# Routed experts run on packed blocks of their chosen tokens instead of on all tokens

## The chip, the cores and the metric

One core of a Trainium2 chip runs the whole program in one launch. The metric is the device time of one execution in microseconds. TensorE (PE) multiplies, PEld is its weight load, VectorE is DVE, ScalarE ACT, GpSimd POOL, and SyncE (SP) issues most transfers.

## What is computed

The input is 32 sequences of 64 tokens with 128 features, 2048 rows. Four residual blocks follow each other, each on layer-normed rows: an attention over a context, a first mixture of experts, a layer of two attentions (context and itself) with a recurrence of 64 steps and a feed-forward, and a second mixture of experts. The change is in the first mixture:

```python
def _expert(x, wg, wu, wd):
    return jax.nn.silu(x @ wg) * (x @ wu) @ wd
shared_out = _expert(x, shared_gate, shared_up, shared_down)
probs = jax.nn.sigmoid(x @ Wr * routing_bias)
scores, idx = jax.lax.top_k(probs, 2)
scores = scores / scores.sum(-1, keepdims=True)
weights = zeros((t, 7)).at[arange(t)[:, None], idx].add(scores)
for e in range(7):
    combined = combined + _expert(xf, routed_gate[e], routed_up[e], routed_down[e]) * weights[:, e:e + 1]
return shared_out + combined
```

One shared expert works for every token, seven routed ones have a weight of zero for all but two experts of a token. An expert is 128 to 352 to 128 wide.

## The kernel before, in words

There are no tiles that a planner places: each engine has a program of its own, written out in its order, and semaphores join them. Rows lie in `X` as 16 tiles of 128 tokens; `xnT` holds the normed rows transposed.

**First attention** (`step0`, 16 steps, one tile each). GpSimd meanwhile adds results into `X` (L457) and splits the expert weights into a high and a low part (`wgP`, `wuP`, L481 and L483).

**First expert stage** (L755 to L827 on TensorE, L1218 on ScalarE, L1517 on VectorE). Four groups of 512 tokens; in each, 22 chunks of 128 hidden columns over all eight experts. A chunk is three products for the gate and three for the up part (L763: high by high, high by low, low by high, 512 columns each), a SiLU (L1221), and a multiplication (L1536). After an expert's chunks `down` multiplies back (L773, 12 products in 24 instructions for four tiles), and VectorE adds the result into `X` with the token's weight for that expert (L1529), which is zero for five of the seven. Routing (`route`, L1443) finds these weights in pieces between the multiplications. The rows of a finished group are normed for the next stage while the next group runs.

**Second attention** (`step1`, 32 steps, two for each tile, L829 on TensorE, L1239, L1559). Step m does the softmax of step m, the norm of m-2 and the head expansion `kexp` of m+2 (`front`, L1376) on VectorE. TensorE turns the probabilities, makes the next scores when the softmax is done, and projects three steps ahead. GpSimd copies each tile's columns (`kv_copy`, L503, and two more copies) in one fixed order, and each copy waits for a projection. For the last four tiles it also computes the root (`mean_of`, `variance_of`, three `refine_of`, 21 linked instructions) and the rows. 12 of the steps run in a loop with register addresses.

**Recurrence and second expert stage** follow from about 446 us. The latter already gathers its rows by GpSimd's indirect transfers (L565), with a table made by a chain of linked VectorE instructions (L1672 to L1706).

Instructions on one engine that depend on each other are linked by a semaphore of their own (`link`, `rlink`, `nlink`).

## Time and profile before

| | |
|---|---|
| median of 3 runs | 706.09 us (694.38 to 706.49) |
| profiled execution | 695.83 us, its span 693.9 us |
| PE, PEld busy | 651.7 us (94%), 550.2 us (79%) |
| DVE, ACT, POOL busy | 433.1 us (62%), 309.0 us (45%), 157.9 us (23%) |
| chain that ended last | PE 78%, DVE 12%, issue 4%, ACT 3% |
| its first lines | PE L763 16%, PE L773 12%, PE L975 7% |
| mean granted clock of TensorE | 0.972 |

Busy time is the share of the span in which an engine works; the chain is followed back from the last instruction to what released each step. A group's row ends with the idle time of its engine just before it and what ended that.

### The profile page before, as it was taken

What the parts mean: (1) busy time and instruction counts of PE and PEld (TensorE: products, weight loads), DVE (VectorE), ACT (ScalarE), POOL (GpSimd) and SP (SyncE); (2) the same over time, 40 slices, a digit from 0 to 9 for tenths busy, and PEclk for the clock granted to TensorE, in tenths of its full rate; (3) what the DMA queues carried; (4) which work ended last, traced back from release to release, by engine and by line L of the source; (5) the groups of instructions that cost most, each with busy time, mean ns of one, the idle gap of its engine ahead of it and who ended that gap; (6) DMA issues with size and microseconds to landing.
All of it is one profiled execution on the core that took longest, in us unless ns stands there. A gap on an engine that the chain in (4) does not pass through costs nothing.

```text
span 693.9 us, 16189 instructions
## 1 busy us (share of the span) xinstructions
PE 651.7 (94%) x6353; PEld 550.2 (79%) x6353; DVE 433.1 (62%) x1039; ACT 309.0 (45%) x853; POOL 157.9 (23%) x332
## 2 busy tenths in 40 slices
PE   6899899999999999988899999899999999998995
PEld 2688779888889888876677777689999999954784
DVE  5799758748756755679999999722333333353453
ACT  1799842323222222337788777632333333310320
POOL 3746630140000000013300001000003042304675
PEclk9999999999999999999999999985999999988998
DMA  6802000000000000023422210000000010041210
GB/s 197 270 18 71 7 2 1 1 1 1 1 1 1 1 0 1 1 59 101 98 60 74 66 37 4 2 1 1 1 16 16 10 24 12 12 100 34 63 58 29
DMA packets 30229, 25.25 MB, mean 36 GB/s; under 512 B 3903, under 2 KB 26817, under 8 KB 29906
## 3 DMA queue, kind: packets, MB, share of 16 engines
q1 hardware_dynamic: 28562, 21.17, 10.9%
q0 software_dynamic: 1600, 3.15, 1.5%
q8 instruction: 46, 0.75, 0.5%
q14 instruction: 21, 0.17, 0.1%
HBM read 19.59 MB, written 5.51 MB: 36 GB/s over the span
## 4 chain that ended last, share of the span: by engine, by line
PE 78%; DVE 12%; issue 4%; ACT 3%; DMA 1%; POOL 0%; POOLq 0%; DVEq 0%; SPq 0%
PE SC L763 16%; PE PT L773 12%; PE SC L975 7%; PE MI L669 5%; PE PT L659 5%; PE SC L650 3%; PE SC L1078 3%; PE SC L937 2%; PE SC L888 2%; PE PT L943 2%; DVE mx L1396 2%; DVE kexp L1376 2%; DVE sc L1393 2%; PE PJ L632 2%; PE SC L893 2%
## 5 line engine op out<-in xcount | busy, mean ns | idle before, releaser
L1221 ACT ACTIVATE big<-SC 128x512 f32<-128x512 f32 x88 | 52.5, 598 | 145.2 <-PE SC L763 145.1
L773 PEld LDWEIGHTS PT<-wd,big 128*128 128x128 f32 (+1 forms) x768 | 90.2, 191 | 2.8 <-issue 0.4
L773 PE MATMUL PT<-wd,big 128*128 128x128 f32 (+1 forms) x768 | 90.7, 275 | 0.0
L1536 DVE TENSOR_TENSOR big<-SC,big 128x512 f32<-128x512 f32 (+1 forms) x88 | 60.5, 689 | 42.1 <-PE SC L763 32.7
L763 PE MATMUL SC<-xP,wgP 128*128 128x512 f32 x264 | 79.0, 408 | 1.0 <-DVE big L1539 0.5
L763 PE MATMUL SC<-xP,wuP 128*128 128x512 f32 x264 | 74.7, 391 | 0.0
L1626 DVE SCALAR_TENSOR_TENSOR ab<-th 128x64 f32<-128x64 f32 x64 | 14.7, 230 | 75.7 <-ACT th L1271 75.7
L763 PEld LDWEIGHTS SC<-xP,wuP 128*128 128x128 f32 x264 | 49.6, 188 | 10.9
L669 PEld LDWEIGHTS MI<-vblk,PTs 128*64 128x64 f32 x1536 | 49.0, 138 | 11.6 <-ACT oT L1160 2.8
L669 PE MATMUL MI<-vblk,PTs 128*64 128x18 f32 x1536 | 53.5, 212 | 4.6 <-ACT big L1165 1.7
L975 PE MATMUL SC<-Hall,lw 128*128 128x32 f32 x378 | 55.2, 285 | 1.3 <-DVE Hall L1633 1.2
L975 PEld LDWEIGHTS SC<-Hall,lw 128*128 128x128 f32 x378 | 50.2, 202 | 7.7 <-DVE Hall L1633 5.9
L1145 ACT ACTIVATE vblk<-PJ 64x64 f32<-64x64 f32 x192 | 42.7, 222 | 28.8 <-PE MI L669 15.2
L1155 ACT ACTIVATE PTs<-PT 128x512 f32<-128x512 f32 x96 | 52.2, 595 | 6.7 <-PE PT L659 5.6
L763 PEld LDWEIGHTS SC<-xP,wgP 128*128 128x128 f32 x264 | 46.1, 189 | 10.5 <-DVE big L1539 2.0
L1271 ACT ACTIVATE th<-SC 128x96 f32<-128x96 f32 x64 | 16.0, 250 | 85.9 <-PE SC L975 84.9
L659 PE MATMUL PT<-ident,sc 128*128 128x128 f32 x384 | 53.1, 282 | 0.6 <-ACT sc L1150 0.6
L1150 ACT ACTIVATE sc<-sc 128x1024 f32<-128x1024 f32 x48 | 50.9, 1060 | 0.6 <-DVE sc L1398 0.6
L1529 DVE SCALAR_TENSOR_TENSOR X<-PT,r,X 128x128 f32<-128x128 f32 x112 | 31.6, 345 | 25.0 <-PE PT L773 24.8
L659 PEld LDWEIGHTS PT<-ident,sc 128*128 128x128 f32 x384 | 41.8, 142 | 2.3 <-issue 0.8
L1385 DVE TENSOR_REDUCE mx<-SC 128x16 f32<-128x1024 f32 x32 | 39.0, 1220 | 4.1 <-PE SC L650 4.1
L1389 DVE TENSOR_TENSOR sc<-SC,mx 128x1024 f32<-128x1024 f32 x32 | 39.2, 1225 | 3.2
(281 smaller groups left out, 1233.5 us busy)
## 6 DMA issues: line engine op xcount, KB each, us to landing
kvs<-in_ctxT SPq DMA_DIRECT2D x32, 64.0 KB, 2.0
w1s<-in_e1w SPq DMA_DIRECT2D x8, 256.0 KB, 2.8
w2s<-in_e1w SPq DMA_DIRECT2D x8, 256.0 KB, 3.1
wg<-in_wg SPq DMA_DIRECT2D x1, 1408.0 KB, 6.1
wu<-in_wu SPq DMA_DIRECT2D x1, 1408.0 KB, 8.6
wd<-in_wd SPq DMA_DIRECT2D x2, 512.0 KB, 7.1
x_mid<-X SPq DMA_DIRECT2D x1, 1024.0 KB, 5.4
X<-x_mid SPq DMA_DIRECT2D x4, 256.0 KB, 4.7
```

Source lines behind the costliest of these rows:

```text
L659: last = pe.transpose(PT[:, h, c * P:c * P + P], sc[p][:, 8 * h + 2 * c:8 * h + 2 * c + 2, :], ident[:, :])
L669: last = pe.matmul(MI[S * b:S * b + S, 18 * c:18 * c + 18], PTs[p][:, c, S * b:S * b + S], vblk[v][:, c, b, :, :], start=True, stop=True)
L763: last = pe.matmul(bank, parts[a][:, o:o + P], xq[b], start=(j == 0), stop=(j == 2))
L773: last = pe.matmul(PT[:, e % 2, t * P:t * P + P], h[0:w, t * P:t * P + P], wd[0:w, e, c, :], start=(c == 0), stop=(c == 2))
L975: last = pe.matmul(gate_at(k, g)[:, j, :], lw[:, 2, w:w + P], h_old, start=False, stop=True, skip_group_check=True)
L1145: last = act.activation(vblk[v][64 * h:64 * h + 64, :, b, h, 0:DK], src[:, :, h, :], ACT.Copy)
L1150: act.activation(sc[p][:, :, :], sc[p][:, :, :], ACT.Exp).then_inc(s["exp_done"], 1)
L1155: act.activation(PTs[p][:, 4 * h:4 * h + 4, :], PT[:, h, :].rearrange("p (c t) -> p c t", c=4), ACT.Copy).then_inc(s["pt_copied"], 1)
L1221: act.activation(sg[a % 2], SC[:, a % 2, :], ACT.Silu).then_inc(s["silu_done"], 1)
L1385: dve.tensor_reduce(mx[p][:, :].rearrange("p (r j) -> p r j", r=RG), ps, AX.X, ALU.max).then_inc(s["max_done"], 1)
L1389: dve.tensor_tensor(t4, ps, mx[p][:, :].rearrange("p (r j) -> p r j", r=RG).unsqueeze(3).broadcast_to([P, RG, HR, S]), ALU.subtract).then_ ...
L1536: last = dve.tensor_tensor(hT[e % 2][0:w, c, :], SC[0:w, 2 + a % 2, :], sg[a % 2][0:w, :], ALU.mult)
```

## The change

The shared expert still runs for all tokens, three chunks and one `down` per group. The routed experts run in 38 blocks of 128 slots (`NB`), packed by expert, each expert's slots starting on a new block.

- All 16 tiles are normed and routed before the first block. VectorE picks the two best experts, TensorE ranks the tokens of each expert by 17 products with triangles and ones, VectorE turns ranks into slots, and 32 one-hot products give each slot's token. The normed rows and the weights are stored to memory (`x_rows`).
- For each block GpSimd fetches 128 rows of 135 values (`fetch_rows`), TensorE transposes them, ScalarE and VectorE split them into high and low, TensorE reads the block's expert from `ids` (`value_load`) and multiplies with weights at a register address, ScalarE and VectorE make the hidden rows, TensorE transposes and multiplies back, ScalarE scales by the slot's weight, and SP stores the block to `y_rows`.
- Groups 0 and 1 of the shared expert stand ahead of the blocks, 2 and 3 behind.
- When all blocks are stored, GpSimd gathers each token's two results by slot: for tiles 0 to 2 into a buffer that VectorE adds, for the others with an add into `X` (`add_first`, `add_second`), group by group in the second attention. VectorE takes the stats of a group at steps 1, 4, 7 and 11 (`filled`), GpSimd then makes its rows (`third_rows`), and they are transposed one at a time in `ROW_AT`.
- The steps of the second attention are written out instead of looped. GpSimd's scaling of the recurrence weights, the bias steps, the copy of `X` through memory and some loads move later in it. Six of the stats move into the first attention.

The core of the diff:

```diff
-QUAD = 4
-NCH = E0 * HID // P
-CHUNKS = [(4 * f + e, c) for f in range(E0 // QUAD) for e in range(QUAD) for c in range(3 if e < QUAD - 1 else 2)]
-LAST = {e: max(a for a, (x, _) in enumerate(CHUNKS) if x == e) for e in range(E0)}
+TOPK = 2
+NB = (TOPK * T + NR * (P - 1)) // P
+XR = D + NR
+RING_X, RING_Y = 7, 4
+WHOLE = 12582912.0
...
+ROW_AT = {3: 2, 4: 4, 5: 6, 6: 8, 7: 10, 8: 11, 9: 12, 10: 13, 11: 14, 12: 17, 13: 18, 14: 19, 15: 20}
+ROW_OF = {m: i for i, m in ROW_AT.items()}
+FILLED = [(0, 1), (1, 3), (3, 5), (5, 8), (8, 12), (12, NT)]
+STATS_AT = {1: 2, 4: 3, 7: 4, 11: 5}
...
+            for b in range(NB):
+                sp.wait_ge(s["y_kept"], b + 1)
+                sp.dma_start(y_rows[b * P:b * P + P, :], y_out[b % RING_Y]).then_inc(y_stored[b % RING_Y], 16)
...
+            for b in range(NB):
+                if b >= RING_X:
+                    pool.wait_ge(s["xt_done"], b - RING_X + 1)
+                    pool.wait_ge(s["w_ready"], b - RING_X + 1)
+                fetch_rows(b)
...
+            def add_y(c, group):
+                for i in range(*FILLED[group]):
+                    pool.indirect_dma_start(X[:, i, :], None, y_rows,
+                                            bass.IndirectOffsetOnAxis(ap=slots[:, c * NT + i:c * NT + i + 1], axis=0),
+                                            bounds_check=NB * P - 1, oob_is_err=True, compute_op=ALU.add
+                                            ).then_inc(y_fetched[group % 3], 16)
+
+            def add_first(group):
+                pool.wait_ge(s["acc_done"], 2 if group < 4 else GRP)
+                add_y(0, group)
+
+            def add_second(group):
+                lo, hi = FILLED[group]
+                pool.wait_ge(y_fetched[group % 3], y_before(group) + 16 * (hi - lo))
+                add_y(1, group)
...
+            def third_rows(group):
+                lo, hi = FILLED[group]
+                pool.wait_ge(s["ln_stats"], 2 * NT + hi)
+                mean_of(lo, hi)
+                variance_of(lo, hi)
+                for _ in range(3):
+                    refine_of(lo, hi)
+                for i in range(lo, hi):
+                    pool.tensor_scalar(XN3[i], X[:, i, :], mean[:, i:i + 1], rstd[:, i:i + 1],
...
             def kv_copy(i):
+                pool.wait_ge(s["row3_kept"], i + 1)
                 pool.wait_ge(s["proj_done"], NU0 + 2 * i)
...
+            for i in range(3):
+                for c in range(TOPK):
+                    fetch_y(c, i, y_in[:, 2 * i + c, :], 0 if i == 0 else 1)
+            add_first(2)
             kv_copy(0)
-            pool.wait_ge(s["down_done"], GRP * E0)
+            add_second(2)
+            pool.wait_ge(s["down_done"], GRP)
             pool.memset(bias_parts, 0.0)
             tile(0, 0)
-            pool.wait_ge(s["ln_stats"], 3 * NT)
-            mean_of(12, NT)
+            third_rows(2)
             tile(1, 1)
-            variance_of(12, NT)
-            refine_of(12, NT)
+            add_first(3)
             tile(2, 0)
-            refine_of(12, NT)
-            refine_of(12, NT)
+            add_second(3)
             tile(3, 1)
-            rows_of(xn_last, 12, 0, 4)
+            third_rows(3)
+            add_first(4)
+            tile(4, 0)
+            add_second(4)
+            tile(5, 1)
+            third_rows(4)
+            add_first(5)
+            tile(6, 0)
+            add_second(5)
+            tile(7, 1)
+            third_rows(5)
+            tile(8, 0)
...
-            for q in range(GRP):
-                wait(pe, s["x_split"], q)
-                xq = [part[:, q * 512:q * 512 + 512] for part in xP]
-
-                def product(bank, parts, o):
-
-                    pairs = ((0, 0), (0, 1), (1, 0))
-                    for j, (a, b) in enumerate(pairs):
-                        last = pe.matmul(bank, parts[a][:, o:o + P], xq[b], start=(j == 0), stop=(j == 2))
...
-                for a, (e, c) in enumerate(CHUNKS):
-
-                    wait(pe, s["h_done"], q * NCH + a - 1)
...
-                    product(SC[:, a % 2, :], wgP, a * P).then_inc(s["gate_done"], 1)
-                    product(SC[:, 2 + a % 2, :], wuP, a * P).then_inc(s["gu_done"], 1)
...
+            def block_in(b):
+
+                e = expert_of[b]
+                pe.wait_ge(s["x_hi"], b + 1)
+                wait(pe, s["hb_done"], b - 1)
+                for j, (x, w) in enumerate(((0, 0), (0, 1), (1, 0))):
+                    if j == 2:
+                        pe.wait_ge(s["x_lo"], b + 1)
+                    for u, parts in enumerate((wgP, wuP)):
+                        last = pe.matmul(SC[:, 2 * u + b % 2, 0:HID], xTB[x][b % 2],
+                                         parts[w][:, bass.ds(e * HID + HID, HID)], start=(j == 0), stop=(j == 2))
+                last.then_inc(s["bgu_done"], 1)
...
+            block_turned(0)
+            for k in range(NB + 2):
+                if k < NB:
+                    block_in(k)
+                if k + 1 < NB:
+                    expert_of[k + 1] = pe.value_load(ids[0:1, k + 1:k + 2], min_val=0, max_val=NR - 1)
+                    block_turned(k + 1)
+                if 1 <= k <= NB:
+                    block_h_turned(k - 1)
+                if k >= 2:
+                    block_out(k - 2)
+                if k == NB:
+                    pe.wait_ge(s["hb_done"], NB)
+                    shared_in(2, 0)
+                elif k == NB + 1:
+                    shared_in(2, 1)
+            shared_in(2, 2)
+            pe.wait_ge(s["y_kept"], NB)
+            shared_out(2)
+            shared_in(3, 0)
+            shared_in(3, 1)
+
+            def third_turned(i, at):
+
+                pe.wait_ge(s["row3_dve"], i + 1)
+                pe.transpose(MI[:, at:at + P], XN3[i], ident[:, :]).then_inc(s["row3_turned"], 1)
+            third_turned(0, 0)
...
+                if m in ROW_OF:
                     pe.wait_ge(s["kexp_ready"], n + 3)
+                    pe.wait_ge(s["row3_pool"], ROW_OF[m] - 2)
+                    pe.transpose(PJ[:, 384:512], XN3[ROW_OF[m]], ident[:, :])
...
+                if m - 1 in ROW_OF:
+                    o = ROW_OF[m - 1] * P
                     act.wait_ge(s["proj_done"], n + 3)
+                    act.activation(xnT[:, o:o + P], PJ[:, 384:512], ACT.Copy).then_inc(s["row3_kept"], 1)
...
+            def block_hi(b):
+                act.wait_ge(s["xt_done"], b + 1)
+                wait(act, s["bgu_done"], b - 1)
+                act.activation(xTB[0][b % 2], PT[:, 0, 0:P], ACT.Copy).then_inc(s["x_hi"], 1)
...
+            block_hi(0)
+            for k in range(NB + 2):
+                if k + 1 < NB:
+                    block_hi(k + 1)
+                if k < NB:
+                    block_silu(k)
+                if 1 <= k <= NB:
+                    block_h_copy(k - 1)
+                if k >= 2:
+                    block_y(k - 2)
...
+            block_lo(0)
+            block_weight(0)
+            for k in range(NB):
+                if k + 1 < NB:
+                    block_lo(k + 1)
+                block_h(k)
+                if k + 1 < NB:
+                    block_weight(k + 1)
+
+            def filled(group):
+                lo, hi = FILLED[group]
+                dve.wait_ge(y_fetched[group % 3], y_before(group) + 32 * (hi - lo))
+                if group < 2:
+                    pair = y_in[:, 2 * lo:2 * hi, :].rearrange("p (i c) d -> p i c d", c=2)
+                    for c in range(TOPK):
+                        dve.tensor_tensor(X[:, lo:hi, :], X[:, lo:hi, :], pair[:, :, c, :], ALU.add
+                                          ).then_inc(s["x_filled"], 1)
+                        dve.wait_ge(s["x_filled"], 2 * group + c + 1)
+                stats(lo, hi)
...
             def step1(m, v, i):
                 n, p = NU0 + m, v % 2
+                if m in STATS_AT:
+                    filled(STATS_AT[m])
...
```

## Rows read from the trace of the kernel before

**Rows 1.** Busy time by stretch: length, each engine's busy time and count, clock, transfers

```profile
87.26:304.20 216.94, 215.56 (x1403) 190.41 (x1402) 142.50 (x376) 64.32 (x116) 16.01 (x18) 1.00 0.02 5
304.20:446.00 141.80, 127.96 (x2194) 99.50 (x2187) 133.03 (x186) 109.82 (x275) 23.68 (x75) 1.00 0.21 56
```

**Rows 2.** Costliest groups: line, engine, tiles, count, busy us, mean ns, idle before

```profile
L773 PE MATMUL PT<-wd,big 128*128 128x128 f32 (+1 forms) x768 | 90.7, 275 | 0.0
L1536 DVE TENSOR_TENSOR big<-SC,big 128x512 f32<-128x512 f32 (+1 forms) x88 | 60.5, 689 | 42.1 <-PE SC L763 32.7
L763 PE MATMUL SC<-xP,wgP 128*128 128x512 f32 x264 | 79.0, 408 | 1.0 <-DVE big L1539 0.5
```

**Rows 3.** Timeline of the first expert stage: start, length, engine, instruction, count

```profile
97.08 0.64 PEld L763 LDWEIGHTS SC<-xP,wgP 128*128 128x128 f32 x3
...
98.44 2.88 PEld L773 LDWEIGHTS PT<-wd,big 128*128 128x128 f32 x24
```

**Rows 4.** Timeline of VectorE, second softmax of the second attention

```profile
310.58 1.21 DVE L1393 TENSOR_TENSOR sc<-SC,tb 128x1024 f32<-128x1024 f32 x1
```

**Rows 5.** Timeline of GpSimd, last residual add of the first attention

```profile
95.06 0.45 POOL L457 TENSOR_TENSOR X<-xo,X 128x128 f32<-128x128 f32 x1
```

**Rows 6.** Timeline of VectorE, linked instructions on 16 columns, ends of nine

```profile
10.72 0.19 DVE L1325 TENSOR_TENSOR mean<-st 128x16 f32<-128x16 f32 x1
...
12.50 0.17 DVE L1337 TENSOR_SCALAR rstd<-guess 128x16 int32<-128x16 int32 x1
```

**Rows 7.** Timeline of VectorE, table of the second expert stage

```profile
618.13 0.29 DVE L1672 TENSOR_REDUCE v<-lg 128x16 f32<-128x128 f32 x1
618.46 0.29 DVE L1673 TENSOR_TENSOR r<-lg,v 128x128 f32<-128x128 f32 x1
...
626.55 3.58 DVE L1700 TENSOR_TENSOR big<-wg,v 128x512 f32<-128x512 f32 x4
```

**Rows 8.** Indirect gathers on GpSimd: timeline, and the landing of line L565

```profile
641.15 1.00 POOL L565 DMA_INDIRECT wu<-rows_in,home  x1 [0.30 <-issue]
642.45 1.00 POOL L565 DMA_INDIRECT wu<-rows_in,home  x1 [0.30 <-issue]
...
DMA to landing us min/median/max: 2.1/2.8/3.2
```

**Rows 9.** Busy time by stretch, columns as in rows 1, around the recurrence's start

```profile
446.00:455.00 9.00, 7.02 (x91) 6.18 (x89) 2.46 (x6) 3.98 (x7) 0.00 (x0) 0.81 0.00 0
468.00:484.00 16.00, 16.00 (x79) 16.00 (x77) 3.96 (x17) 3.43 (x17) 0.00 (x0) 0.50 0.01 2
```

**Rows 10.** Groups of ScalarE's copies out of PSUM, columns as in rows 2

```profile
L1155 ACT ACTIVATE PTs<-PT 128x512 f32<-128x512 f32 x96 | 52.2, 595 | 6.7 <-PE PT L659 5.6
...
L1173 ACT ACTIVATE xo<-MI 128x128 f32<-128x128 f32 x16 | 4.3, 272 | 0.1
```

**Rows 11.** Transfers by issue: engine, count, size, median us to landing

```profile
kvs<-in_ctxT SPq DMA_DIRECT2D x32, 64.0 KB, 2.0
```

**Rows 12.** TensorE's queue, by line: durations in ns, first and last start

```profile
L769 PEldq EVENT_SEMAPHORE  x32: 51/51/51, 96.9 to 303.3; - x32
...
L632 PEldq FUSED_REGOPS  x9: 46/46/65, 382.3 to 431.6; - x9
```

**Rows 13.** Timeline of VectorE, head expansions that close three steps running

```profile
355.08 0.75 DVE L1376 SCALAR_TENSOR_TENSOR kexp<-PJ,cols,hm 128x512 f32<-128x512 f32 x1 [0.21 <-ACT vblk L1145]
...
359.92 0.74 DVE L1376 SCALAR_TENSOR_TENSOR kexp<-PJ,cols,hm 128x512 f32<-128x512 f32 x1
...
363.82 0.75 DVE L1376 SCALAR_TENSOR_TENSOR kexp<-PJ,cols,hm 128x512 f32<-128x512 f32 x1 [0.21 <-ACT vblk L1145]
```

**Rows 14.** GpSimd: two linked instructions in order, and the group of rows

```profile
310.75 0.20 POOL L413 TENSOR_TENSOR mean<-st 128x4 f32<-128x4 f32 x1 [2.55 <-DVE st L1354]
311.04 0.23 POOL L414 TENSOR_SCALAR mean<-mean 128x4 f32<-128x4 f32 x1
...
L436 POOL TENSOR_SCALAR hE<-X,mean,rstd 128x128 f32<-128x128 f32 x4 | 3.1, 792 | 0.0
```

More of the change, by code:

```diff
@@ L86, in steps, with steps_of_tiles @@
     step(n - 1, 1)
-def steps_of_tiles(eng, step):
-    def four(g):
-        for j in range(4):
-            step(4 * g + j, j, 2 * g + j // 2)
-    for g in range(UNROLLED):
-        four(g)
-    with eng.Fori(UNROLLED, NU1 // 4 - 1) as g:
-        four(g)
-    four(NU1 // 4 - 1)
+def steps_of_tiles(step):
+    for m in range(NU1):
+        step(m, m % 4, m // 2)
 def parts_of(e):
@@ L107, in parts_of, with y_all_stored, y_before, x_before @@
     return [(q, 64, 0, 64), (q + 1, 0, 64, 128), (q + 2, 0, 192, 128)]
+def y_all_stored(r):
+    return 16 * len(range(r, NB, RING_Y))
+def y_before(group):
+    return sum(32 * (FILLED[g][1] - FILLED[g][0]) for g in range(group % 3, group, 3))
+def x_before(e):
+    return 16 * len(range(e, NB, RING_X)) if e < RING_X else 0
 def known(v, *values):
@@ L210, in build @@
         lwo = [sb(f"lwo{u}", [P, 4 * P]) for u in range(2)]
+        slots = sb("slots", [P, TOPK * NT], U32)
+        fetch = sb("fetch", [P, NB], U32)
+        ids = sb("ids", [P, NB + 2], I32)
         with ExitStack() as parts_only:
@@ new lines, in shared_in @@
+            def shared_in(q, c):
+                u, w = 3 * q + c, CH[c][1]
+                if c == 0:
+                    wait(pe, s["x_split"], q)
+                wait(pe, s["h_done"], u - 1)
+                for bank, parts, name in ((SC[0:w, u % 2, :], wgP, "gate_done"), (SC[0:w, 2 + u % 2, :], wuP, "gu_done")):
+                    for j, (a, b) in enumerate(((0, 0), (0, 1), (1, 0))):
+                        last = pe.matmul(bank, parts[a][:, c * P:c * P + w], xP[b][:, q * 512:q * 512 + 512],
+                                         start=(j == 0), stop=(j == 2))
+                    last.then_inc(s[name], 1)
@@ new lines, in shared_out @@
+            def shared_out(q):
+                pe.wait_ge(s["h_done"], 3 * q + 3)
+                wait(pe, s["acc_done"], q)
+                for t in range(4):
+                    for c, (_, w) in enumerate(CH):
+                        last = pe.matmul(PT[:, 1, t * P:t * P + P], hT[q % 2][0:w, c, t * P:t * P + P],
+                                         wd[0:w, 0, c, :], start=(c == 0), stop=(c == 2))
+                last.then_inc(s["down_done"], 1)
+            pe.wait_ge(s["w_split"], 2)
@@ new lines, in by_tile @@
+            def by_tile(v):
+                return v.unsqueeze(2).broadcast_to([P, NT, NR])
+            shared_h(0)
+            norm(NU0 - 1, 1)
+            shared_h(1)
+            for i in range(10, 13):
+                dve.wait_ge(s["resid_done"], 2 + i + 1)
+                stats(i, i + 1)
+            shared_h(2)
+            for i in range(13, NT):
+                dve.wait_ge(s["resid_done"], 2 + i + 1)
+                stats(i, i + 1)
+            dve.wait_ge(s["ln_stats"], 2 * NT)
@@ L1554, in _ @@
+            first_guess(0, 1)
+            shared_h(10)
+            for _ in range(3):
+                refine(0, 1)
+            third_rows(0, 1)
+            shared_h(11)
+            front(1, NU0, 0)
+            acc(3)
+            filled(1)
+            dve.wait_ge(s["ln_stats"], 2 * NT + 3)
+            rsqrt(1, 3)
+            third_rows(1, 3)
+            front(2, NU0 + 1, 1)
+            soft(1, NU0, 0, 0)
             front(1, NU0 + 2, 0)
-            dve.wait_ge(s["acc_done"], GRP * E0 + 2)
```

626 lines of the change are left out of this document (371 added, 255 removed).

## Prediction

> **What bounds the kernel now.** I read the busy time by stretch first, then the costliest groups, then the order of time inside a stretch. The first expert stage runs from 87.26 to 304.20 us and TensorE is busy for 215.56 of its 216.94 us; the second attention, up to 446 us, is VectorE's: 133.03 of 141.80 us [rows 1]. The groups name the work of the stage [rows 2]: 264 gate and as many up products of 512 columns, and 768 half passes of the down product. In order of time, one chunk (three gate, three up products) takes 1.36 us, from 97.08 to 98.44, and the 24 instructions of a down product 2.88 us [rows 3]. So one group of 512 tokens costs 22 x 1.36 + 8 x 2.88 = 53 us and four 212 us, the whole stage: all eight experts run over all tokens, and nothing but TensorE's own work fills it.
>
> **What goes.** Of each group only the shared expert stays, 3 x 1.36 + 2.88 = 7.0 us, 28 us in all. Routed experts become 38 blocks. What comes in their place has four parts; the anchor on each side is the second softmax of the second attention, which began at 310.58 us [rows 4].
>
> **Part 1, from the last residual to the first block.** All sixteen tiles must now be routed before the first block. The last residual add is done at 95.5 [rows 5]; six bn_stats moved into the first attention, at about 0.2 us each, make it 96.7. Then one chain, mostly on VectorE. A linked instruction on 16 columns comes every 0.22 us [rows 6], on 128 columns every 0.33, and 512 columns take about 0.9, first one included [rows 7].
> - The last stats and 18 linked steps of the root: 4.3, to 101.
> - Rows, transposes, evacuations by VectorE and ScalarE, twelve logit products behind each other: 6.6, to 107.6.
> - Sigmoid and two rounds of five steps, 15 x 0.33, and a wait for the exponential, 0.9: to 113.4.
> - TensorE has the shared chunks of group 1 queued ahead of the rank products, and the third of those waits for VectorE: 0.7 + 1.4 + 1.5, to 117.
> - Slots: nine small steps, three of some 200 columns, three of 1216 columns at about 1.35: 7.3, to 124.3.
> - 32 one-hot rows at 0.2 (a linked step of their width is 0.33): 6.4, to 130.7; fetch list, 1.3.
> - Expert list, last shared product and the group's down product, which stands ahead of the blocks and whose sum VectorE must add: 8, to 140. The gathers start at 132 and land 2.8 us after issue [rows 8], within it. SP's five stores of rows and weights stand ahead of them; the last can go at 115, so 17 us cover it.
> Nothing covers this part but 14 us of shared work: TensorE, the bound, mostly waits. I allow 4 us either way. TensorE's clock stood at 0.81 over a stretch with a wait of some two microseconds [rows 9]; this part holds longer ones, so I add 3 us for first blocks at the lower level (from 0 to 7).
>
> **Part 2, the blocks.** TensorE per block: six products of 352 columns at 0.227 x 352/512 = 0.156, so 0.94; four transposes and six down passes at the 0.12 of a down instruction [rows 3], 1.20; together 2.14 us. ScalarE: two copies of 128 columns at 0.27, one of 384 and the SiLU of 352 at under 0.6 each [rows 10], under 1.75. VectorE: two elementwise passes under 0.69 [rows 2] and two small steps, under 1.85. GpSimd gathers every 1.3 us, the gather for a block seven blocks ahead, 15 us against a landing of 2.8 [rows 8]; the store has four buffers, 8.6 us against 2.0 [rows 11]. All lie beside TensorE. What no row shows is TensorE's queue reading the block's expert from SBUF and turning it into addresses. Such address operations exist at 46 ns each [rows 12], and I count about eight, 0.4 us. For the read itself the ends are 0.05 us, the waits and register operations of this queue, and 2.0 us, a small DMA to its landing [rows 11]. It is no transfer over a queue, so it lies nearer the lower end. The queue also runs ahead: the wait in front of the first down product was passed at 96.9, its first weight load started at 98.44 [rows 12, 3], so 1.5 us of cover. Behind a read stand the next block's transpose, hence ScalarE's and VectorE's split of it, and the next products. I take 2.35 us a block, ends 2.1 and 3.0: 38 x 2.35 = 89.3, from 143 to 232.3.
> The Trainium skill (DMA: Bandwidth & Descriptors, section Latency and other measured facts) gives a floor of some 600 ns for a register load from memory. With none of it covered, 38 x 0.6 = 23 us would come on top; under a lead of 1.5 us, nothing.
>
> **Part 3, hand-over.** After the last block's turn: its down product, scaling and store, 4.2 us; landing 2.0; two gathers, 0.5 + 1.3 + 2.8; VectorE's down sum of group 2, two adds, stats, 18 linked steps between four shared multiplications, 8; transpose, copy, projection, the head expansion, 4.6; scores, the sum of group 3, two tiles filled, again 18 steps, 9; first softmax and one expansion, 3.6. That is 36, with shared work of groups 2 and 3 inside. The second softmax begins at 268.3, which is 42.3 us earlier.
>
> **Part 4, the late rows.** Steps come in pairs of 4.84 and 3.90, 8.75 us [rows 13]. VectorE now reads the stats of groups of tiles at the start of steps 1, 4, 7 and 11, and waits there for both gathers of each tile. Queued behind that wait are the step's softmax, norm and head expansion, for which TensorE's next scores and ScalarE's exponential wait. GpSimd's program order sets when they land. For the read at step 7, from the start of step 5: row 4 is turned and copied, 1.4; three small copies of a tile, 1.0; group 3's root, 21 steps at 0.29, and three rows at 0.79, 8.5 [rows 14]; four first gathers, 5.5; next tile's copies, 1.0; four second gathers after the first have landed, 4.4; landing, 2.8. Sum 24.6; step 7 is due after 8.75, so it waits 15.9. At step 11 the same with four rows: 16.7. At step 4, counted from the second softmax, 20.0 against 12.9: 7.1. Together 39.7 us, and no earlier work fills them, since the three other engines wait for VectorE. Order alone, with all the rest free, would leave 3.4 + 9.4 + 9.4 = 22, as the second gathers stand behind copies that need the row of the step before; a landing of an adding gather, which no row shows, is put at the plain one's 2.8 (2.1 to 4.0). Nine more bn_stats there add 1.8, and a lower clock after three long waits some 5 (0 to 10). The written-out loop takes away register work that no stretch waits for: nothing. What SP loads later (expert weights, tables) is due after 600 us, the turned copy of X when the recurrence starts; GpSimd scales the recurrence's weights between tiles 8 and 10, where it has no other work: nothing for either.
>
> **Sum.** Against the profiled execution, 695.83 us (span 693.9), which is 1.5% below the median of the runs shown, 706.09: 695.8 - 42.3 + 39.7 + 1.8 + 5 = 700.0.
>
> **Rivals.** (a) Slower: the read of the expert isn't covered. TensorE's queue then waits in every block; if it takes the 2.1 end of a small transfer less the lead of 1.5, that is 0.6 more, 2.95 us a block, 723 us. It decides above about 2.6 us a block. For it: the lead may be spent, since waits stand between read and products. Against: [rows 12]. (b) Slower: the block loop stays at the lower clock. The stretch 468 to 484 shows 0.50 with TensorE busy throughout [rows 9]. At 1.2 GHz a block takes 4.3 us: 774. Against it: stretches as dense as this one ran at 1.00 [rows 1]. (c) A gather of 512-byte rows is issued in half of the 1.3 us that rows of 1 KB took: the waits of part 4 shrink to 2.9 + 9.7 + 10.6, and the time to 684. Against: the issue has 128 rows either way. (d) Faster: the gathers are there when VectorE asks, because the steps run late for other causes or GpSimd runs ahead; without waits and clock loss 655 to 660. Against it stands GpSimd's order. If routing overflowed the 38 blocks the change would not do what it says, but 4096 slots and at most 127 of padding for each of seven experts fill 38 at most.
>
> **Chances.** Forecast 0.50 (own range 680 to 718), a 0.20, b 0.05, c 0.12, d 0.13. A measurement here tells about 2% from no change, so faster is below 682 and slower above 710. Faster: d, part of c and of the forecast, 0.13 + 0.05 + 0.05. Slower: b, most of a, some of the forecast, 0.05 + 0.18 + 0.08, and 0.01 of c. Same: 0.45. From 662 to 730 all but 0.19 is inside: half of d, b, and the upper end of a are out.
>
> **What would show it.** Right: products of blocks about 2.35 us apart and none left of the eight-expert groups; first block near 140; VectorE idle on gathers three times in the second attention, 7, 16 and 17 us. Wrong: blocks over 2.6 us apart with the queue's read ahead of the gap (a), PEclk at 0.5 there (b), gather pitch under 1 us (c), no idle before the three reads (d), or a first block before 130 or after 150.

## The result and the profile after

The changed kernel takes 715.27 us (median of 4, 707.18 to 717.52) against 702.52 us for the kernel before (median of 4): a ratio of 1.0231, 95% interval 1.0138 to 1.0323. I had forecast 700.0 us, about 1% below the median shown then. The time lies in the range, but the change is slower where I had expected a small gain or no difference: the interval lies above 1, though its lower end is under 2%. Where some executions of one kernel fall into a slower state, as in the run without late gathers below, only the others are counted.

The profiled execution took 716.91 us, 1.6 above its median, and that of the kernel before 695.83, 6.7 below its own. What follows compares these two, so it has 21.1 us to explain where the medians differ by 12.8. The page after: span, busy times, the clock slices, the shares of the chain.

```profile
span 715.0 us, 15986 instructions
...
PE 600.5 (84%) x5894; PEld 504.1 (70%) x5894; DVE 380.9 (53%) x997; ACT 321.2 (45%) x945; POOL 267.9 (37%) x479
...
PEclk9999987699999857657659995995999999988997
...
PE 63%; DVE 15%; issue 7%; POOL 6%; DMA 4%; ACT 3%; POOLq 0%; DVEq 0%; ACTq 0%; SPq 0%
```

TensorE has 51 us less to do and the span is 21 us longer. GpSimd and DMA, which held some 1% of the chain before, now hold 10% of it. Three points divide the span: the second softmax, the first step of the recurrence, the end. On VectorE's timeline after:

```profile
256.38 1.21 DVE L1640 TENSOR_TENSOR sc<-SC,tb 128x1024 f32<-128x1024 f32 x1
...
281.45 0.68 DVE L1601 BATCH_NORM_STATS2 st<-X 128x6 f32<-128x128 f32 x3 [8.30 <-DMA X<-y_rows,slots]
...
316.91 0.87 DVE L1601 BATCH_NORM_STATS2 st<-X 128x6 f32<-128x128 f32 x4 [18.11 <-DMA X<-y_rows,slots]
...
360.82 0.87 DVE L1601 BATCH_NORM_STATS2 st<-X 128x6 f32<-128x128 f32 x4 [22.75 <-DMA X<-y_rows,slots]
...
475.25 0.23 DVE L1937 SCALAR_TENSOR_TENSOR ab<-th 128x64 f32<-128x64 f32 x1 [2.63 <-ACT th L1518]
```

In brackets stands how long VectorE was idle, and what ended it: the three reads at steps 4, 7 and 11 wait 8.30 + 18.11 + 22.75 = 49.2 us. Before, the recurrence began at this instruction:

```profile
458.30 0.23 DVE L1626 SCALAR_TENSOR_TENSOR ab<-th 128x64 f32<-128x64 f32 x1 [2.63 <-ACT th L1271]
```

The bill: the second softmax comes 54.2 us earlier (256.38 against 310.58 [rows 4]). From there to the recurrence it takes 218.87 us instead of 147.72, 71.15 more. From the recurrence to the end it takes 239.8 instead of 235.6, 4.1 more. Together +21.1, the difference of the spans.

The blocks themselves are what they were meant to be. The lines of TensorE and its queue, with durations in ns and first and last start:

```profile
L964 PE MATMUL SC<-wgP,xTB x114: 318/324/657, 140.9 to 219.3; 128*128 x114
```

```profile
L994 PEldq TENSOR_LOAD <-ids x37: 296/300/310, 141.3 to 216.7; - x37
```

From the fourth block on, the first products of two blocks stand 2.08 us apart, up to the last block, which begins at 218.60.

### The profile page after: what moved, and what is told of

Same layout as the page of the kernel before. It is cut to its first block, busy times and chain, and to the rows that moved or that the text cites. A ratio compares the mean times of both kernels' runs of the same rounds, so it can differ in the third digit from the quotient of the medians.

```text
span 715.0 us, 15986 instructions
## 1 busy us (share of the span) xinstructions
PE 600.5 (84%) x5894; PEld 504.1 (70%) x5894; DVE 380.9 (53%) x997; ACT 321.2 (45%) x945; POOL 267.9 (37%) x479
## 4 chain that ended last, share of the span: by engine, by line
PE 63%; DVE 15%; issue 7%; POOL 6%; DMA 4%; ACT 3%; POOLq 0%; DVEq 0%; ACTq 0%; SPq 0%
PE SC L1170 7%; PE SC L964 5%; PE MI L798 5%; PE PT L788 5%; PE PT L982 4%; POOL X L577 3%; PE SC L779 3%; DMA X<-y_rows,slots 3%; PE SC L1273 3%; PE SC L1132 2%; PE SC L1083 2%; PE PT L1138 2%; PE SC L1088 2%; PE SC L1093 2%; PE PT L903 2%
## 5 line engine op out<-in xcount | busy, mean ns | idle before, releaser
L798 PEld LDWEIGHTS MI<-vblk,PTs 128*64 128x64 f32 x1536 | 54.9, 151 | 12.8 <-issue 2.9
L788 PE MATMUL PT<-ident,sc 128*128 128x128 f32 x384 | 61.0, 310 | 0.0
L559 POOL DMA_INDIRECT wu<-x_rows,fetch x38 | 38.0, 1000 | 55.8 <-PE PT L953 32.7
L788 PEld LDWEIGHTS PT<-ident,sc 128*128 128x128 f32 x384 | 48.4, 158 | 1.8 <-ACT lwo L1401 0.2
L779 PE MATMUL SC<-kexp,qT 32*64 32x256 f32 x768 | 38.3, 460 | 10.2 <-DVE sc L1636 9.8
L1360 ACT ACTIVATE big<-MI,cols 128x128 f32<-128x128 f32 x32 | 15.6, 486 | 69.4 <-PE MI L804 69.4
L577 POOL DMA_INDIRECT X<-y_rows,slots x26 | 41.0, 1576 | 12.8 <-DMA X<-y_rows,slots 6.6
L774 PE MATMUL SC<-mrow,sel 2*64 2x256 f32 x256 | 13.8, 496 | 38.0 <-DVE sc L1640 38.0
L964 PE MATMUL SC<-wgP,xTB 128*128 x114 | 40.9, 359 | 0.9 <-ACT xTB L1447 0.9
L1601 DVE BATCH_NORM_STATS2 st<-X 128x6 f32<-128x128 f32 x48 | 10.7, 279 | 56.7 <-DMA X<-y_rows,slots 49.2
L605 POOL COPY kvs<-xnT 128x128 f32<-128x128 f32 x16 | 6.7, 416 | 90.2 <-PE PJ L763 58.3
```

The source lines that it names most:

```text
L559: pool.indirect_dma_start(x_in[b % RING_X], None, x_rows, bass.IndirectOffsetOnAxis(ap=fetch[:, b:b + 1], axis=0), bounds_check=T - 1, oob ...
L577: pool.indirect_dma_start(X[:, i, :], None, y_rows, bass.IndirectOffsetOnAxis(ap=slots[:, c * NT + i:c * NT + i + 1], axis=0), bounds_chec ...
L779: last = pe.matmul(SC[S * b:S * b + S, r, 0:HR * S], qT[p][32 * r:32 * r + 32, S * b:S * b + S], kexp[p][32 * r:32 * r + 32, :, S * b:S * ...
L788: last = pe.transpose(PT[:, h, c * P:c * P + P], sc[p][:, 8 * h + 2 * c:8 * h + 2 * c + 2, :], ident[:, :])
L798: last = pe.matmul(MI[S * b:S * b + S, 18 * c:18 * c + 18], PTs[p][:, c, S * b:S * b + S], vblk[v][:, c, b, :, :], start=True, stop=True)
L964: last = pe.matmul(SC[:, 2 * u + b % 2, 0:HID], xTB[x][b % 2], parts[w][:, bass.ds(e * HID + HID, HID)], start=(j == 0), stop=(j == 2))
```

## Experiments

**Waits and order.** My theory was that GpSimd's program order makes the waits: it can't issue a group's gathers before rows and copies that wait for later steps. GpSimd's timeline of the changed kernel between two reads shows it:

```profile
289.87 0.19 POOL L473 TENSOR_TENSOR mean<-st 128x3 f32<-128x3 f32 x1
...
298.37 1.68 POOL L577 DMA_INDIRECT X<-y_rows,slots  x1 [0.17 <-issue]
...
304.10 1.56 POOL L577 DMA_INDIRECT X<-y_rows,slots  x1 [0.31 <-issue]
...
308.12 1.57 POOL L577 DMA_INDIRECT X<-y_rows,slots  x1 [1.66 <-DMA X<-y_rows,slots]
...
313.71 1.55 POOL L577 DMA_INDIRECT X<-y_rows,slots  x1 [0.30 <-issue]
331.23 0.29 POOL L605 COPY kvs<-xnT 128x128 f32<-128x128 f32 x1 [15.96 <-ACT xnT L1493]
...
331.92 1.14 POOL L473 TENSOR_TENSOR mean<-st 128x4 f32<-128x4 f32 x1
```

The last instruction shown is the first of a group's root, which uses the stats. Those read at 281.45 were used only at 289.87, and those of 316.91 only at 331.92: in between stands a tile copy that waits for a row of a later step (15.96 us idle, most of it after the stats were there). The first experiment moves the rows ahead of that copy:

```diff
-            tile(3, 1)
             third_rows(3)
+            tile(3, 1)
             ...
-            tile(5, 1)
             third_rows(4)
+            tile(5, 1)
             ...
```

> GpSimd makes the rows of groups 3, 4 and 5 ahead of the tile whose copy waits for a row of a later step; nothing else is changed. Theory (GpSimd's program order makes the waits): its idle times of 6, 13.4 and 13.5 us between the stats and the rows go, so VectorE waits about 8.3, 11.5 and 9.5 us at its reads in steps 4, 7 and 11 instead of 8.3, 18.1 and 22.8; 20 us less, about 695 us. Rival A (the gathers themselves, at 1.87 us an issue and two rounds that land behind each other, are the limit): the waits stay within 2 us, 715. Rival B (TensorE at its lower clock is late anyway): the waits shrink by as much, but the steps between grow by half of it or more: 705 to 710.

691.98 us, ratio to the kernel before 0.9888 [0.9810, 0.9966]. VectorE's reads:

```profile
282.02 0.68 DVE L1601 BATCH_NORM_STATS2 st<-X 128x6 f32<-128x128 f32 x3 [8.40 <-DMA X<-y_rows,slots]
...
311.93 0.87 DVE L1601 BATCH_NORM_STATS2 st<-X 128x6 f32<-128x128 f32 x4 [12.57 <-DMA X<-y_rows,slots]
...
346.41 0.87 DVE L1601 BATCH_NORM_STATS2 st<-X 128x6 f32<-128x128 f32 x4 [13.33 <-DMA X<-y_rows,slots]
```

34.3 us of waits instead of 49.2: order it is, and neither rival. The third wait came out 4 us longer than I had worked out. Three exchanged lines turn the loss into a gain of 1.1%. Not all of it is theirs: the profiled span falls by 23.7 us, 14.9 of them waits. 6.6 lie behind the recurrence's start, where the clock was 1.00 from 470 to 490 us and 0.65 in the same stretch of the changed kernel (487 to 507); why is not shown.

The second takes the late gathers away, so that tiles 3 to 15 miss their routed results:

```diff
-            add_first(3)
-            add_second(3)
             ...
-                dve.wait_ge(y_fetched[group % 3], y_before(group) + 32 * (hi - lo))
+                if group < 2:
+                    dve.wait_ge(y_fetched[group % 3], y_before(group) + 32 * (hi - lo))
```

> Leaves out both gathers of tiles 3 to 15 (26 transfers), and VectorE's waits for them; tiles 3 to 15 miss their routed results. Theory (the waits cost 49 us and the clock that falls in and after them most of the other 19): from the second softmax to the recurrence 150 to 157 us instead of 218.9, clock near 1.00 up to step 22, in all 645 to 658 us. Rival B (the clock falls for another reason, such as the bias steps at 22 and 23 or the row transposes): the waits go but 15 us or more of slow steps stay, 663 to 670. Of the end: if GpSimd's drain costs about 0.06 us for each indirect transfer of the program (6.5 us behind the last landing with 111, 2.2 with 41), it is 5.0 us here; if it does not hang on their number, 6.5.

654.6 us (651.62 and 657.59), within the theory's range. The stretch that it forecast at 150 to 157 us is not: from the second softmax to the recurrence (length, busy time and count of each engine, clock, transfers):

```profile
257.46:418.12 160.66, 148.86 (x2265) 116.97 (x2266) 132.76 (x194) 114.68 (x289) 52.81 (x147) 0.88 0.17 47
```

58.2 us less than 218.87: the 49.2 of the waits and 9 of slow steps behind them. But 12.9 more than before stay, though VectorE waits for no gather. VectorE's own work is 1.9 of it; 11 are three pairs of steps at a lower clock, which took 11.55, 13.13 and 12.33 us instead of 8.7. Ahead of the second pair's slow part TensorE waits for a row of GpSimd's, which the copy of a tile holds up here too:

```profile
288.21 0.30 PE L1044 MATMUL PJ<-ident,hE 128*128 128x128 f32 x1 [1.33 <-POOL hE L599]
```

More than half of the clock's loss was thus not the gather waits', and my theory, which had the clock near 1.00 up to step 22, was wrong there.

The fourth prices the adding gather:

```diff
-                                            bounds_check=NB * P - 1, oob_is_err=True, compute_op=ALU.add
+                                            bounds_check=NB * P - 1, oob_is_err=False
```

The edit changes a second thing, `oob_is_err`, which says whether an index out of range is an error: the adding gathers have it set, all plain ones of these kernels not.

> The gathers of tiles 3 to 15 write instead of adding, so these tiles lose what they held before. Theory (an adding gather takes 1.87 us from issue to issue where a plain one takes 1.30, for the adding): pitch 1.30 here, each group's two rounds 2 x 3 x 0.57 to 2 x 4 x 0.57 shorter, waits of about 5, 13.5 and 18 us, 12 us less in all: about 703. Rival (the pitch comes from 128 rows going to X beside other traffic, not from the adding): pitch 1.87, waits and time unchanged, 715.

705.77 us; waits of 5.36, 13.83 and 18.08 us, 11.9 less in all. The line in the changed kernel and in this one (ns):

```profile
L577 POOL DMA_INDIRECT X<-y_rows,slots x26: 1548/1562/1677, 235.1 to 357.6; - x26
...
DMA to landing us min/median/max: 3.2/3.3/4.3
```

```profile
L577 POOL DMA_INDIRECT X<-y_rows,slots x26: 992/998/1141, 236.1 to 346.9; - x26
...
DMA to landing us min/median/max: 2.4/2.5/3.7
```

With the 0.30 between two issues that is 1.87 against 1.30 us, and the rival falls. An adding gather as written here costs 0.57 us more on GpSimd, and 0.8 us more from issue to landing; how much of it is the adding and how much `oob_is_err`, no run separates.

The place of the reads alone, with GpSimd's order as it was:

```diff
-STATS_AT = {1: 2, 4: 3, 7: 4, 11: 5}
+STATS_AT = {1: 2, 4: 3, 9: 4, 15: 5}
-ROW_AT = {..., 8: 11, 9: 12, 10: 13, 11: 14, 12: 17, 13: 18, 14: 19, 15: 20}
+ROW_AT = {..., 8: 12, 9: 13, 10: 14, 11: 15, 12: 18, 13: 19, 14: 20, 15: 21}
```

> The changed kernel with the order of GpSimd as it was; VectorE reads the stats of groups 4 and 5 at steps 9 and 15 instead of 7 and 11, and rows 8 to 15 are turned a step later. Theory (the waits are the distance between GpSimd's chain of 31 us per group and the two or four steps that VectorE has in that time): waits of about 8, 7 and 7 us instead of 8.3, 18.1 and 22.8, with some 5 us of stops behind late rows in their place, about 690. Rival (only GpSimd's order matters, and later reads make the rows and the next gathers later by as much): 705 to 715.

695.46 us, waits of 8.25, 8.09 and 2.83 us, 30.0 less, while the stretch from the second softmax to the recurrence shortens by 24.2, to 194.67; the forecast was 690. So a later read shortens the waits as an earlier gather does: the two are one distance.

Both together, with the gathers of a group issued ahead of the rows of the group before (`third_rows` stands for its two halves, root and rows, which the run names apart):

```diff
             add_second(2)
             ...
+            add_first(3)
             tile(0, 0)
+            add_second(3)
             third_rows(2)
             tile(1, 1)
-            add_first(3)
+            add_first(4)
             tile(2, 0)
-            add_second(3)
-            tile(3, 1)
             third_rows(3)
-            add_first(4)
+            tile(3, 1)
+            add_second(4)
             tile(4, 0)
             ...
```

> GpSimd issues the gathers of a group ahead of the rows of the group before, and the stats of groups 4 and 5 are read at steps 9 and 15 instead of 7 and 11, the rows turned up to one step later (8 to 15). Theory (order alone makes the waits): the reads come when both gathers have landed; waits of 0, up to 3 and up to 4 us instead of 8.3, 18.1 and 22.8, so 42 to 49 us less, and with fewer stops a better clock: 660 to 672. Rival A (GpSimd's own work is the bound: 26 gathers at 1.87, three roots and rows of 8.4 to 10.1 us and the copies make some 100 us from 227, while row 12 is due near 330): the wait moves to the rows and the copies of tiles, steps 11 to 18 come 10 to 20 us late in all, 680 to 690.

669.16 us, 0.9634 [0.9562, 0.9705]. One wait of 3.15 us is left of 49.2. The theory's number held, for the waits and for the time.

**The clock.** In the last of these kernels TensorE waits once for VectorE's bias steps, which the change moved from step 6 to step 24. Its timeline, and the stretches behind it:

```profile
383.88 0.33 PE L810 MATMUL MI<-ident,on 128*128 128x128 f32 x1
385.94 0.46 PE L767 MATMUL PJ<-xnT,wat 128*128 128x128 f32 x2 [1.73 <-DVE kexp L1629]
```

```profile
382.00:386.00 4.00, 2.27 (x38) 1.52 (x34) 3.71 (x11) 3.25 (x9) 0.00 (x0) 1.00 0.06 16
386.00:390.00 4.00, 4.00 (x43) 3.73 (x44) 3.83 (x5) 1.24 (x5) 0.82 (x3) 0.54 0.00 0
390.00:394.00 4.00, 4.00 (x43) 2.60 (x42) 1.76 (x2) 1.88 (x5) 0.00 (x0) 0.50 0.02 4
```

Idle for 1.73 us at 1.00, then 0.50, which is 1.2 of 2.4 GHz. The first attempt filled other gaps, two in the hand-over, in this kernel and in the changed one:

```diff
+            pe.wait_ge(s["acc_done"], 3)
+            keep_warm(PT[:, 1, :], 12)
             third_turned(0, 0)
             ...
+            pe.wait_ge(s["acc_done"], GRP)
+            keep_warm(PT[:, 1, :], 16)
             third_turned(1, 0)
```

> As the kernel with the gathers ahead, and TensorE fills its two idle gaps of 4 us in the hand-over (ahead of the rows of tile 0 and of tiles 1 and 2) with 12 and 16 dummy products. Theory (the clock of the first steps is lost to these gaps): clock 1.00 from 250 to 270 us where it was 0.50, steps 1 to 3 in 8.8 us instead of 11.8, 3 to 6 us faster than without them. Rival (it falls for lack of work in the steps themselves): clock and time within 1 us of the kernel without them.

669.83 us, no difference. The clock is 1.00 from 240 to 260 us, and 0.75 and 0.50 from 260 to 280: the spell, as I call a stretch at the lower clock, came one step later. The theory missed. The products did their work, but the faster steps now reached the row of tile 3 before GpSimd had made it, and the spell follows this new wait:

```profile
264.88 0.39 PE L1062 MATMUL PJ<-ident,hE 128*128 128x128 f32 x1 [2.88 <-POOL hE L601]
```

In the changed kernel:

> The changed kernel with the same 12 and 16 dummy products, the order of GpSimd as it was. Theory (GpSimd's chain sets when the gathers land, whatever the steps do): steps 1 to 3 gain 3 us from the clock and the wait at step 4 grows by as much, 8.3 to about 11; the time stays within 1% of 715. Rival (the lower clock is a loss of its own beside the waits): 3 to 5 us faster, waits as before.

713.07 us, waits of 8.14, 21.89 and 22.59 us. The time is as the theory had it, but not the waits: the first stayed, and the second grew by 3.8 us.

Then the gap of step 24 was filled too, and one where step 9 waits for the read:

```diff
+FILL = {9: 24}
             ...
+            def fill(n, k):
+                pe.wait_ge(s["pt_copied"], 2 * n)
+                for _ in range(k):
+                    pe.matmul(PT[:, 1, 0:P], warm[:, 0:P], warm[:, 0:P], start=True, stop=True)
             ...
+                if m in FILL:
+                    fill(n, FILL[m])
             ...
+                if known(m, BIAS_ROWS + 1):
+                    fill(n, 12)
```

> As the kernel with the gathers ahead, with dummy products of TensorE in four gaps: the two of the hand-over, 24 products of 128 columns where step 9 waits for VectorE's read (3 us), and 12 in step 24, where TensorE waits 1.7 us for the bias steps of VectorE and the clock fell for 13 us right behind. Theory (a spell at 0.50 begins at such a gap, each costs 3 to 4 us): two or three of the four spells of the attention go, mean clock from the second softmax to the recurrence 0.92 or more instead of 0.83, 8 to 12 us less, about 659. Rival (the spells come whatever fills the gaps, as they moved and did not go when only the hand-over was filled): clock 0.80 to 0.86, 667 to 672.

663.92 us, 0.9456 [0.9361, 0.9551], between the two forecasts. The stretch around step 24, the last columns being clock and transfers:

```profile
360.00:370.00 10.00, 9.96 (x183) 7.57 (x181) 9.39 (x15) 9.00 (x25) 1.40 (x4) 1.00 0.04 10
370.00:380.00 10.00, 9.61 (x157) 7.83 (x157) 9.46 (x17) 7.73 (x21) 1.86 (x3) 1.00 0.03 9
380.00:390.00 10.00, 8.67 (x154) 6.62 (x152) 9.50 (x18) 7.25 (x20) 0.83 (x3) 1.00 0.03 8
```

That spell is not there; three others still are, and the mean clock of the attention is 0.87. Without the waits for gathers the same is tried in the kernel without late gathers, with the hand-over and step 24 filled:

```diff
+            keep_warm(PT[:, 1, :], 12)
             ...
+            keep_warm(PT[:, 1, :], 16)
             ...
+                if known(m, BIAS_ROWS + 1):
+                    pe.wait_ge(s["pt_copied"], 2 * n)
+                    for _ in range(12):
+                        pe.matmul(PT[:, 1, 0:P], warm[:, 0:P], warm[:, 0:P], start=True, stop=True)
```

> Leaves out both gathers of tiles 3 to 15 and VectorE's waits for them, as the second kernel of this study, and fills TensorE's gaps in the hand-over and in step 24 with the dummy products. Theory (the slow steps that stay without any wait, 11 us, begin at these gaps): second softmax to recurrence 150 to 154 us instead of 160.7, mean clock 0.95 or more instead of 0.88, in all about 651. Rival (the written-out attention runs at the lower clock for part of its time for another reason): 158 us or more, clock 0.90 or less, 656 to 660.

647.08 us, and the stretch:

```profile
254.33:406.82 152.49, 140.16 (x2277) 110.40 (x2276) 132.27 (x194) 114.13 (x289) 52.86 (x147) 0.94 0.18 50
```

8.2 us less than without the products, of the 11 that were open, in one run. The pairs of steps say which. The pair behind step 24 takes 8.72 us instead of 12.33, 3.6 less. The pair behind GpSimd's late row takes 8.73 instead of 13.13, 4.4 less, though nothing was filled there and the wait is still the same:

```profile
285.03 0.30 PE L1048 MATMUL PJ<-ident,hE 128*128 128x128 f32 x1 [1.37 <-POOL hE L599]
```

The clock stayed at 1.00 behind it this time. The third spell, in steps 1 to 3, is still there, with 11.46 us, though the hand-over is filled. So at most 3.6 us are the products', and the run does not decide between theory and rival.

The other traces say how far a gap explains a spell. At step 24 the same gap of 1.73 or 1.74 us stands unfilled in nine kernels, with the clock at 1.00 ahead of it. In seven the clock falls to 0.50 within 4 us; in two, those with the rows first and with the fixed expert, it stays at 1.00:

```profile
416.94 0.46 PE L761 MATMUL PJ<-xnT,wat 128*128 128x128 f32 x2 [1.74 <-DVE kexp L1623]
```

In the two kernels where this gap is filled it stays at 1.00. And the kernel before had the gap too, at step 6 and longer, with the clock at 1.00 from 318 to 360 us:

```profile
338.54 0.46 PE L632 MATMUL PJ<-xnT,wat 128*128 128x128 f32 x2 [2.17 <-DVE kexp L1376]
```

So slow steps came behind gaps of TensorE, those of the gather waits and others, but a short gap isn't enough. What decides which one brings a spell is not shown. Behind the long waits it came each time: in the changed kernel the clock is 0.50 from 284 to 296, from 317 to 329 and from 361 to 373 us, right behind the three reads. The Trainium skill (TensorE: Matmul & The Clock Gate, section HAM oscillation) describes a kernel whose clock falls at each wait for a transfer; at these three reads the trace agrees.

A last attempt put the last read at step 16:

```diff
-STATS_AT = {1: 2, 4: 3, 9: 4, 15: 5}
+STATS_AT = {1: 2, 4: 3, 9: 4, 16: 5}
-ROW_AT = {..., 12: 18, 13: 19, 14: 20, 15: 21}
+ROW_AT = {..., 12: 19, 13: 20, 14: 21, 15: 24}
```

> As the kernel with four gaps filled, but the last group's stats are read at step 16 instead of 15 and rows 12 to 15 turned in steps 19, 20, 21 and 24. Theory (the last wait, 3.75 us at step 15, is GpSimd's remaining lateness, and a spell at 0.50 begins behind it): the wait goes and with it one spell, 4 to 7 us less, 657 to 660. Rival (GpSimd is the bound, so that a later read makes the rows of group 5 late by as much and step 19 waits for them): within 2 us of 664.

669.81 us, 6 slower than with the read at 15, so both forecasts missed. VectorE waits for no gather any more. TensorE waits for a row of GpSimd's once:

```profile
265.08 0.45 PE L1070 MATMUL PJ<-ident,hE 128*128 128x128 f32 x1 [2.27 <-POOL hE L602]
```

This is tile 3's row in step 2, as in the run with only the hand-over filled, ahead of all that this change touches. For no row of the last group does TensorE wait for GpSimd, so the rival isn't confirmed. From the second softmax to the recurrence it takes 175.86 us instead of 169.42, at a mean clock of 0.82 instead of 0.87, with spells from 265 to 280 and from 330 to 365. Why they are longer here stays open. At step 24 the last row is now turned ahead of the products, behind a gap of 1.65 us, and the clock stays at 1.00.

**The read of the expert.**

```diff
-                    expert_of[k + 1] = pe.value_load(ids[0:1, k + 1:k + 2], min_val=0, max_val=NR - 1)
+                    expert_of[k + 1] = (k + 1) * NR // NB
```

> TensorE takes each block's expert from a fixed list instead of reading it from SBUF, so blocks meet the weights of other experts. Theory (the read of 0.30 us runs ahead of the products and is covered): products of blocks stay 2.08 us apart, and the time is within 1% of the changed kernel's. Rival (the read costs something in each block): 1.8 us apart or less, 38 x 0.3 = 11 us faster.

712.52 us; first and last products of the blocks:

```profile
L964 PE MATMUL SC<-wgP,xTB x114: 318/324/429, 141.7 to 218.6; 128*128 128x352 f32 x114
```

The steady distance is 2.08 us with the read and without it, so there the read costs nothing. The first five blocks begin within 9.14 us with it and within 7.59 without, but from 142 to 146 us the clock was 0.69 and 0.50 with it and 1.00 without, so what of this is the read's is not shown. This run's waits for gathers, 14.20, 22.24 and 18.94 us, sum to 55 where the changed kernel had 49, at a shorter time: steps that happened to run faster only waited longer.

**The end.** The last scatter began at 689.39 before and at 706.19 after, 231 us behind the recurrence's start both times, yet the end came 4.5 and 8.8 us later. The drains, the instructions with which GpSimd and SyncE close the program, in the kernel before and after (ns, start in us):

```profile
L115 POOLq DRAIN  x1: 6672/6672/6672, 687.0 to 687.0; - x1
...
L115 SPq DRAIN  x1: 13/13/13, 691.8 to 691.8; - x1
```

```profile
L125 POOLq DRAIN  x1: 10957/10957/10957, 703.8 to 703.8; - x1
...
L125 SPq DRAIN  x1: 13/13/13, 708.5 to 708.5; - x1
```

GpSimd's ends some 2 us behind SyncE's before, 6.3 after. Without the 26 adding gathers it was 5.6, with 26 plain ones in their place 7.7. Counting gathers and scatters, these programs have 40, 84 and 110 plain indirect transfers (40 before, 84 without the adding ones, 110 with plain ones), and their drains last 6.67, 10.27 and 12.39 us: 0.082 for each transfer. So 40 plain gathers were added to the kernel before, issued from 429.9 to 601.1 us:

```diff
+            for k in range(40):
+                pool.indirect_dma_start(spare[:, :], None, io["x"].rearrange("t (a b) -> (t a) b", a=2),
+                                        bass.IndirectOffsetOnAxis(ap=spare_at[:, 0:1], axis=0), ...
+                                        ).then_inc(s["spare_in"], 16)
+                pool.wait_ge(s["spare_in"], 16 * k + 16)
```

> The kernel before with 40 more plain gathers of 128 rows of 256 bytes, issued by GpSimd during the recurrence and landed there, where it has no work. Theory (GpSimd's drain at the end costs about 0.08 us for each plain gather of the program, as 40, 84 and 110 of them ended 1.96, 5.57 and 7.69 us after SyncE's): the drain ends 1.96 + 3.3 = 5.2 us after SyncE's, and the program is 3.3 us longer for it. Rival (the drain hangs on something else in the changed program, such as transfers into X or the stage's order): 2.0 us as before.

```profile
L115 POOLq DRAIN  x1: 9938/9938/9938, 774.4 to 774.4; - x1
...
L115 SPq DRAIN  x1: 13/13/13, 779.1 to 779.1; - x1
```

774.4 + 9.9 - 779.1 = 5.2 us, as expected, though the last of the 40 was issued 173 us ahead of the drain. The program itself took 786.4 us, which I had not expected: each gather was waited for, 40 times 4.3 us made GpSimd late for the rows of the second expert stage. Only the drain is read from this run.

## Why the prediction missed

- **What bounds, what goes.** Right: the eight-expert groups vanish, TensorE's work falls.
- **Part 1.** Predicted: first block at 140, 143 with the clock. Measured 140.88. Ranks were there at 119.15 instead of 117, the one-hot rows ended at 130.9 instead of 130.7. The clock did fall (0.53 from 130 to 140): the group's down product took 5.49 us instead of 2.88 [rows 3], and the first four blocks 0.84 more than four later ones, 3.4 together where I had allowed 3. So what lies behind the fetch list was, at full clock, some 2.6 us shorter than I had it, and the close agreement of 140 and 140.88 is partly luck.
- **Part 2.** 2.35 us a block predicted, 2.08 measured, below the 2.14 of TensorE's work as I had added it up: this term was mis-sized by 10 us. Everything beside TensorE stayed hidden, and so did the read, which rival (a) feared. A read took 0.30 us; the Trainium skill (DMA: Bandwidth & Descriptors, section Latency and other measured facts) gives a floor of some 600 ns for a `tensor_load`. The measurement decides: half of that here.
- **Part 3.** 36 us predicted, 36.6 measured (219.8 to 256.4). The first three parts give 54.2 us instead of 42.3.
- **Part 4, the term that failed.** The mechanism was right, at all three places: 7.1, 15.9 and 16.7 us predicted, 8.3, 18.1 and 22.8 measured. Two sizes were off. I had priced the adding gather at the plain one's 1.3 us [rows 8] and its landing at the plain one's too; it is 1.87, and the run with plain gathers, without `oob_is_err`, shows waits 11.9 us shorter: 37.3, against my 39.7. And for the lower clock I took 5 us "after three long waits", at most 10. What remains of the attention's 71.15 after 49.16 of waits and 3.2 of VectorE's work is 18.8, at a mean clock of 0.74 where the kernel before had 0.99. Without the gathers and their waits 11 of it stay, so less than half came behind the waits. The rest are spells that I had not counted on, in steps 1 to 3, behind a row that GpSimd makes late, and behind the bias steps at step 24. Their place is shown; their cause only so far that a gap of TensorE stands ahead of them, since the gap of the bias steps brought no spell in the kernel before and in two of nine kernels after.
- **What lies behind.** I put nothing there; the recurrence and the second expert stage took the same time to the last scatter, but 44 more plain and 26 adding indirect transfers made GpSimd's drain 4.3 us longer. No row that I read pointed at it.
- **The sum.** -42.3 + 39.7 + 1.8 + 5 = +4.2 predicted; -54.2 + 49.2 + 3.2 + 18.8 + 4.1 = +21.1 measured. The errors that spoke for the change (12 us) were smaller than those against it (29 us). By the medians it came out slower by 2.3%, the side to which I had given 0.32; that the time still fell into 680 to 718 is owed to the 12 us, not to part 4.
- **Rivals.** (a) didn't happen, with a read of 0.30 us; nor did (b) and (c): after the first blocks the loop ran at 1.00, and gathers came every 1.30 us or more. (d), no waits, is what the experiments made of it: with the order and the reads changed 669.16 us, and 663.92, 5.4% below the kernel before, with dummy products in TensorE's gaps as well.

## What to carry to other kernels

Where one engine issues transfers and also does small work that waits for a later step, its program order decides when data lands: put every issue ahead of any wait that comes due later, and read the result as late as its first use allows (here the last read at step 15 did better than at 16, for a reason that stays open). Price an operation that no row shows from above as well, since a transfer that computes may cost more to issue than a plain one. When work is taken off a busy TensorE, list the gaps that it leaves, not only the waits: some are followed by slow steps, and slow steps took 18.8 us of the attention here, beside 49.2 of waits. And before you fill a gap, ask what the faster steps will wait for next.

## What the runs showed of the hardware

- An indirect gather of 128 rows of 512 bytes that adds, with `oob_is_err` set, holds GpSimd 1.56 us and lands 3.3 us after issue; a plain one, without it, 1.00 and 2.5.
- GpSimd's drain at the end of the program grows by 0.082 us for each plain indirect transfer issued in it (between 40 and 110), 40 of them issued 173 us and more ahead of it included; the 26 adding gathers made it 0.69 us longer, 0.027 each.
- Reading a register from SBUF on TensorE's queue took 0.30 us (0.49 for the first) and held up no product in the steady part of the block loop.
- An idle time of 1.73 us on TensorE at the same step was followed by a clock of 0.50 in seven kernels and by 1.00 in two; one of 2.17 us in the kernel before by 1.00. Where the clock fell in the kernel without late gathers, the next pair of steps took 12.33 us instead of 8.7.
